# Placing each PSUM drain by the next use of its bank instead of by a fixed lag

## The edit

After all units and drains are listed, a pass from the last drain to the first gives each drain a new place. It stands behind the split of the unit that next waits for its bank when the drain belongs to the head, and one unit earlier otherwise; at most six and at least two units behind its own product; and never behind the place of a later drain, so that their order stays. The number of drains and everything else on the engines is the same.

```diff
         joined_pair(BIG + _stretch)
 N_UNITS = len(UNITS)
+
+
+_next = {}
+for _u, _unit in enumerate(UNITS):
+    for _n in _unit.bank_free:
+        if _n:
+            _next.setdefault(_n - 1, _u)
+_place = N_UNITS
+for _n in range(len(DRAINS) - 1, -1, -1):
+    _d = DRAINS[_n]
+    _place = min(_place, max(_d.unit + 2, min(_next.get(_n, N_UNITS) - (_d.unit >= HEAD_END), _d.unit + 6)))
+    _d.lead = _place - _d.unit
```

## What the kernel has to compute

```python
d = x.shape[1]                                   # 64, batch 512
pw = x[:, pairs[:, 0]] * x[:, pairs[:, 1]]
tp = x[:, trips[:, 0]] * x[:, trips[:, 1]] * x[:, trips[:, 2]]
feats = jnp.concatenate([x, pw, tp], axis=1)
h = feats @ W + b
mu = jnp.mean(h, axis=-1, keepdims=True)
var = jnp.var(h, axis=-1, keepdims=True)
hn = (h - mu) * jax.lax.rsqrt(var + 1e-5) * gamma + beta
return jax.nn.relu(hn)
```

## Baseline

| | |
|---|---|
| time, median of 3 | 871.08 us |
| profiled execution, its time / its span | 872.2 us / 870.4 us |
| PE busy | 855.4 us (98%), 3742 matmuls |
| DVE busy | 753.4 us (87%) |
| ACT busy | 323.7 us (37%) |
| PE share of the chain that ended last | 90% |
| drains on DVE (L936 with acc as input) | 206.6 us, 296 of 746 ns each |
| splits on DVE (L909) | 330.5 us, 328 of 1018 ns each |

### Profiler output for the unedited kernel

The page is one execution under the profiler, slowest core; times in us unless marked ns, Lnnn a source line. Parts: engine busy times, 40 slices in busy tenths (PEclk is TensorE's granted clock), DMA queues, the critical chain, the costliest instruction groups (busy, mean ns, idle before and its releaser), DMA issues.

```text
span 870.4 us, 10621 instructions
## 1 busy us (share of the span) xinstructions
PE 855.4 (98%) x3742; PEld 704.7 (81%) x3742; DVE 753.4 (87%) x923; ACT 323.7 (37%) x376; POOL 6.1 (1%) x23
## 2 busy tenths in 40 slices
PE   7999899999999999999999999999999999999996
PEld 6888788888888888888888888888888888777885
DVE  5998998998898989879988898898979858587796
ACT  2432233433343334334343333333334424242431
POOL 2000000000000000000000000000000000000000
PEclk8999999999999999999999999999999999999999
DMA  9969400423547574835819358363281352718501
GB/s 264 295 214 315 149 24 14 158 94 112 195 118 222 154 252 132 267 98 184 263 61 362 85 178 270 108 243 89 91 318 56 120 164 76 239 66 258 143 1 48
DMA packets 78141, 141.40 MB, mean 162 GB/s; under 512 B 9321, under 2 KB 9577, under 8 KB 78089
## 3 DMA queue, kind: packets, MB, share of 16 engines
q1 hardware_dynamic: 65833, 117.86, 43.1%
q10 hardware_dynamic: 12256, 22.88, 7.7%
HBM read 126.09 MB, written 14.61 MB: 162 GB/s over the span
## 4 chain that ended last, share of the span: by engine, by line
PE 90%; DVE 6%; issue 2%; DMA 1%; ACT 0%; ACTq 0%; DVEq 0%
PE psum L1022 30%; PE psum L1024 30%; PE psum L1023 30%; DVE acc L936 3%; DVE w_lo L909 1%; DMA w_raw<-w 1%; PE psum L1042 1%; DVE a_lo L902 1%; DVE w_raw L926 0%; PE psum L1047 0%; ACT w_hi L835 0%; ACT prod L846 0%; DVE stats L988 0%; DVE acc L987 0%; DVE sums L894 0%
## 5 line engine op out<-in xcount | busy, mean ns | idle before, releaser
L1022 PE MATMUL psum<-w_hi,a_hi 128*128 128x512 f32 x1234 | 480.7, 390 | 3.6 <-DVE acc L936 3.6
L1023 PE MATMUL psum<-w_lo,a_hi 128*128 128x512 f32 x1234 | 480.1, 389 | 0.0
L1024 PE MATMUL psum<-w_hi,a_lo 128*128 128x512 f32 x1234 | 480.1, 389 | 0.0
L835 ACT CAST w_hi<-w_raw 128x1024 fp32r<-128x1024 f32 (+1 forms) x328 | 286.8, 891 | 484.3 <-PE psum L1024 301.6
L909 DVE TENSOR_TENSOR w_lo<-w_raw,w_hi 128x1024 fp32r<-128x1024 f32 (+1 forms) x328 | 330.5, 1018 | 72.7 <-ACT w_hi L835 72.1
L1022 PEld LDWEIGHTS psum<-w_hi,a_hi 128*128 128x128 f32 x1234 | 231.6, 188 | 54.5 <-DVE w_lo L909 3.3
L1024 PEld LDWEIGHTS psum<-w_hi,a_lo 128*128 128x128 f32 x1234 | 231.6, 188 | 48.2
L1023 PEld LDWEIGHTS psum<-w_lo,a_hi 128*128 128x128 f32 x1234 | 231.6, 188 | 47.8
L936 DVE SCALAR_TENSOR_TENSOR acc<-psum,scale,acc 128x512 f32<-128x512 f32 x296 | 206.6, 746 | 28.7 <-PE psum L1024 28.3
L926 DVE TENSOR_TENSOR w_raw<-w_raw 128x1024 f32<-128x1024 f32 (+1 forms) x136 | 155.3, 1142 | 1.2 <-DMA w_raw<-w 0.7
L881 DVE TENSOR_TENSOR prod<-left,right 128x512 f32<-128x512 f32 (+1 forms) x50 | 34.2, 685 | 0.0
(11 more groups left out here) (47 smaller groups left out, 66.2 us busy)
## 6 DMA issues: line engine op xcount, KB each, us to landing
w_raw<-w SPq DMA_DIRECT2D x16, 1536.0 KB, 10.4
w_raw<-w SPq DMA_DIRECT2D x12, 1024.0 KB, 6.6
w_raw<-w SPq DMA_DIRECT2D x14, 768.0 KB, 5.5
w_raw<-w SPq DMA_DIRECT2D x8, 1280.0 KB, 8.3
w_raw<-w SPq DMA_DIRECT2D x18, 512.0 KB, 7.4
q_list<-prod ACTq DMA_DIRECT2D x35, 256.0 KB, 2.6
left<-q_list SPq DMA_DIRECT2D x9, 512.0 KB, 9.6
p_list<-prod ACTq DMA_DIRECT2D x16, 256.0 KB, 6.9
```

The costliest lines, as they stand in the source:

```text
L835: nc.scalar.copy(w_hi[0:rows, unit.ring:unit.ring + unit.width, :], w_raw[0:rows, unit.raw:unit.raw + unit.width, :]).then_inc(hi_ready, 1)
L1022: nc.tensor.matmul(psum[:, bank, :], hi, wh, start=start, stop=False, skip_group_check=True)
L1023: nc.tensor.matmul(psum[:, bank, :], hi, wl, start=False, stop=False, skip_group_check=True)
L1024: return nc.tensor.matmul(psum[:, bank, :], lo, wh, start=False, stop=stop, skip_group_check=True)
```

## On the chip

Change in run time: +0.31%.

| | before | after |
|---|---|---|
| time, median of 7 runs each | 871.12 us (870.42 to 872.72) | 874.27 us (873.80 to 874.74) |
| ratio after / before | | 1.0031, 95% interval 1.0022 to 1.0041 |
| profiled execution, its time / its span | 872.2 / 870.4 us | 873.8 / 872.0 us |
| DVE waiting for PE ahead of drains | 28.3 us in 34 waits | 23.2 us in 11 waits |
| DVE waiting for ScalarE ahead of splits | 72.1 us in 63 waits | 82.7 us in 76 waits |

The lines of the profile have moved by 12: matmuls are L1034 to L1036, drains L948, splits L921, differences L938, builds L914, sums L903 to L908.

The account below looks back on a forecast made before the run. TensorE was taken to bound the kernel, idle only while waiting for drains, 3.6 us in five waits. The sum was 871.1 - 2.2 + 2.8 = 871.7 us, given as 871.4 us since slack may absorb part, within 869.0 to 873.3.

Parts of the forecast that it names:

- head gain: At 85 to 95 us: TensorE's waits for drains of 0.45 + 1.75 us go, a gain of about 2.2 us.
- late loss: Three late pairs: 1.15 us lost in each of the first two, half of it in the third, 2.8 us.
- slack: No place named: some slack may absorb part, so 871.4 us is said in place of the sum of 871.7 us.
- The main cause: Late pairs: two of four pack drains stand ahead of P2's split, moving about 1.15 us of split behind VectorE's wait.
- the early one should go: TensorE's idle time at 85 to 95 us: units 27 and 28 drain at a lag of 2, gaining about 2.2 us.
- Elsewhere longer lags fill VectorE's waits, which TensorE does not feel: Outside the early and late places: longer drain lags fill VectorE's waits without TensorE feeling it; no term in the sum.

## Review

### Why the prediction was wrong

The forecast was 871.4 us, practically no change; the kernel took 874.27 us against 871.12 us. The sum was a head gain of 2.2 us and a late loss of 2.8 us, with 0.3 us taken off for slack. The traces show a gain of 0.85 us and a loss of 3.30 us, measured as stall: what the gaps between TensorE's matmuls have above the usual 0.227 us. So of the 2.9 us between forecast and result 1.35 us is the head gain that did not come, 0.5 us is late loss beyond the forecast, 0.3 us is the slack, and 0.7 us stands in no stall.

**The main cause was named and is shown.** In front of each of the three late pairs (the last three joined pairs, each behind a stretch of packs), the new rule puts the drains of PSUM banks 4 and 5, filled by the last pack, ahead of the split of P2, because P2 opens those banks. At that point VectorE waits for TensorE to end the pack. The split (1.2 us) had been done inside that wait; now it is done behind it, and VectorE then works without a gap until past the end of the pair, so the drains and splits that TensorE waits for come later by it. With these six drains of 300 moved alone, the kernel before took 874.70 us against 871.47 us without the move. With these six put back alone, the changed kernel took 871.27 us, the time of the kernel before (871.47 us). That the order of wait and split is how they cost the time is read from the traces: the work behind the wait runs 1.04 us later after the wait ends in the second late pair, and the stall there grew by 1.02 us. VectorE's busy time hardly changed (753.4 and 751.4 us).

The Trainium skill, page "Trainium Architecture — The Big Picture", section "Inside one NeuronCore", says that each engine has its own instruction stream and meets the others only through semaphores. The trace agrees: VectorE's wait of 3.68 us ahead of the second late pair ended with TensorE's matmul. Behind that drain stood the split of P2, whose cast on ScalarE had started at 763.41 us and taken 1.06 us; it ran only at 770.17 us.

**The size of that loss was nearly right.** Forecast were 1.15 us in each of the first two pairs and half of it in the third; measured were 1.02, 1.02 and 0.77 us.

**The step that failed: "the early one should go", 2.2 us.** Two one-tile groups in the head need their banks soon, and their drains did move forward. TensorE's stall before unit 28 went (0.72 us), and the one before unit 29 fell from 1.96 to 0.63 us. But the four drains of unit 27 (2.7 us) now stand ahead of the split of unit 30, in front of four small sums (1.5 us) that stood ahead of it before too, and TensorE waits 1.20 us for that split. This is the order before, with the drains of unit 27 behind the last of these lines, at 93.84 us:

```profile
89.14 2.72 DVE L936 SCALAR_TENSOR_TENSOR acc<-psum,scale,acc 128x512 f32<-128x512 f32 x4
91.77 0.42 DVE L891 TENSOR_TENSOR sums<-prod 128x256 f32<-128x256 f32 x1
...
93.24 0.68 DVE L909 TENSOR_TENSOR w_lo<-w_raw,w_hi 128x512 fp32r<-128x512 f32 x1
```

This is the order after, in the same view of VectorE:

```profile
86.29 2.73 DVE L948 SCALAR_TENSOR_TENSOR acc<-psum,scale,acc 128x512 f32<-128x512 f32 x4
88.92 1.22 DVE L914 TENSOR_TENSOR a_lo<-sums,a_hi 128x1024 fp32r<-128x1024 f32 x1
90.06 0.69 DVE L921 TENSOR_TENSOR w_lo<-w_raw,w_hi 128x512 fp32r<-128x512 f32 x1
90.66 2.73 DVE L948 SCALAR_TENSOR_TENSOR acc<-psum,scale,acc 128x512 f32<-128x512 f32 x4
93.30 0.43 DVE L903 TENSOR_TENSOR sums<-prod 128x256 f32<-128x256 f32 x1
...
94.77 0.68 DVE L921 TENSOR_TENSOR w_lo<-w_raw,w_hi 128x512 fp32r<-128x512 f32 x1
```

VectorE is full there (4.97 of 5 us at 90 to 95 us, before and after), so most of what one split gains another loses, and 2.68 us of stall in the head became 1.83 us. The forecast priced the removed stall and not what took its place in line. With the sums of the changed kernel moved behind the split of unit 30, that stall went, one of 0.90 us came before unit 31 and one of 0.96 us at 117 to 120 us, and the time was 874.90 us against 871.39 us for the kernel before on the same chip.

**A stall that is in no term of the sum: the load of a pack.** In the trace after, TensorE stalls for 0.70 us in place of 0.21 us at the packed tile that it begins at 755 us, because the tile's rows of W land late. SyncE issues the load, ScalarE casts what landed; the rows below are the first issue and the cast, in the kernel before and then in the changed kernel with the six drains put back, where the stall is 1.53 us:

```profile
743.63 3.51 SPq L677 DMA_DIRECT2D w_raw<-w  x8
753.80 0.62 ACT L835 CAST w_hi<-w_raw 128x512 fp32r<-128x512 f32 x1 [10.37 <-DMA w_raw<-w]
```

```profile
741.62 4.24 SPq L689 DMA_DIRECT2D w_raw<-w  x8
753.37 0.62 ACT L847 CAST w_hi<-w_raw 128x512 fp32r<-128x512 f32 x1 [11.31 <-DMA w_raw<-w]
```

The same times in all seven traces, in us:

| kernel | first issue to cast | first issue to TensorE ready | stall |
|---|---|---|---|
| before | 10.17 | 11.47 | 0.21 |
| after | 10.92 | 11.73 | 0.70 |
| after, six pack drains put back | 11.75 | 11.73 | 1.53 |
| before, six pack drains moved | 10.86 | 11.51 | 0.86 |
| before, head drains moved | 11.13 | 11.35 | 1.28 |
| before, pack drains one step later | 11.05 | 11.46 | 1.10 |
| after, sums behind the split of unit 30 | 10.06 | 11.63 | 0 |

Where TensorE comes early the load is issued early too: it is ready 11.35 to 11.73 us after the first issue in every trace. The stall follows the time from the issue to the cast, 10.06 to 11.75 us. So the traces do not show that a gain in the head is taken back here: with the head's drains alone moved, the load took 0.96 us longer and TensorE was only 0.12 us closer to it. Whether the change makes the load longer or it varies between executions is open, with one trace of each kernel, and so is whether the 0.49 us here belongs to the change. With the head's drains alone moved the ratio of the times was 0.9991 (0.9976 to 1.0005), which holds a gain of 0.85 us as well as none.

**"Elsewhere longer lags fill VectorE's waits, which TensorE does not feel" held.** Those waits went from 34 to 11, from 28.3 to 23.2 us, and waits for ScalarE grew from 72.1 to 82.7 us; between 120 and 720 us TensorE has no stall in either trace. Together the two kinds of wait come to 100.4 and 105.9 us.

**Open:** 0.7 us of the 3.15 us between the medians is not in the stalls. In the profiled executions of all seven kernels the third unit starts at 16.0 to 18.7 us, and 25 runs of the kernel before range from 870.14 to 874.44 us, so a start that differs could hold it; it was not isolated.

### What to carry to other kernels

On an engine that executes in order, ask of every instruction that waits what stands behind it and could run now: "as late as the next use allows" may still put a wait for another engine ahead of ready work, and where that engine then has no gap, that work is lost time (here 1.02 us of stall for one split of 1.2 us). Price a reordering at the full engine by the new order, by naming the next thing that the bottleneck engine will wait for, and not by the wait that disappears. Before calling a later stall the price of an early gain, measure what it waits for from its own start: here a load took 10.06 to 11.75 us from issue to cast in seven traces, and the stall behind it went from 0 to 1.53 us with it and not with the head's gain.

### What was unexpected in the hardware

The time of a kernel with identical work at its start varies there: the third unit's first matmul starts at 16.0, 16.8, 16.9, 17.6, 17.7, 18.2 and 18.7 us in the seven traces. In the first 20 us the granted clock is 0.83 in the trace before (a part of the stretch at 1.2 GHz in place of 2.4 GHz) and 1.00 in the trace after, and TensorE's busy time there is 15.61 and 17.83 us. The clock alone does not order the starts: with the head's drains alone moved it is 0.91 there, and the third unit starts first of all, at 16.0 us. So a difference of a microsecond or two between two single executions says nothing until the starts are taken out.

One step of lag costs time either way, for different reasons: with the drains behind the packs at a lag of 2 (six of the twelve), 3, and 4 (all twelve, and P1's six with them) the kernel took 874.70, 871.47 and 872.98 us.
